# Two token tiles' output products inside the last attention frame, and W_O's low parts on GpSimd

**Profile.** The page is one execution under the profiler, slowest core; times in us unless marked ns, Lnnn a source line. Parts: engine busy times, 40 slices in busy tenths (PEclk is TensorE's granted clock), DMA queues, the critical chain, the costliest instruction groups (busy, mean ns, idle before and its releaser), DMA issues.

```text
span 1925.4 us, 33285 instructions
## 1 busy us (share of the span) xinstructions
PE 1862.7 (97%) x9090; PEld 1535.3 (80%) x9090; DVE 1573.2 (82%) x2831; ACT 1206.3 (63%) x2381; POOL 983.5 (51%) x907
## 2 busy tenths in 40 slices
PE   7999999999999999999999999999986699999998
PEld 5888888888888888888888888878875588888886
DVE  4889899899999998989899999989898566645554
ACT  4777777777777777777777777777776112222221
POOL 1566565666666666656566666666656222211110
PEclk9999999999999999999999999999999799999999
DMA  4012021111110111101111111011131555401100
GB/s 131 23 39 50 23 50 28 46 39 45 34 50 23 51 34 39 50 23 51 28 45 35 50 34 46 28 50 27 30 99 60 181 199 188 142 28 44 44 22 23
DMA packets 103000, 107.58 MB, mean 56 GB/s; under 512 B 16561, under 2 KB 73905, under 8 KB 100785
## 3 DMA queue, kind: packets, MB, share of 16 engines
q1 hardware_dynamic: 99824, 100.59, 17.5%
q0 software_dynamic: 1280, 4.20, 0.6%
q10 hardware_dynamic: 1728, 0.79, 0.2%
HBM read 80.25 MB, written 25.30 MB: 55 GB/s over the span
## 4 chain that ended last, share of the span: by engine, by line
PE 91%; DVE 4%; issue 2%; DMA 2%; ACT 1%; POOL 0%; SPq 0%; ACTq 0%; DVEq 0%; POOLq 0%
PE bank L783 9%; PE bank L785 9%; PE bank L784 9%; PE bank L849 7%; PE bank L815 6%; PE bank L816 6%; PE bank L814 6%; PE bank L851 6%; PE bank L850 6%; PE bank L1414 3%; PE bank L1415 3%; PE bank L1154 3%; PE bank L1155 3%; PE bank L1156 3%; PE bank L1398 3%; PE bank L1399 3%
## 5 line engine op out<-in xcount | busy, mean ns | idle before, releaser
L527 POOL TENSOR_TENSOR lo_odd<-p_odd,p_hi 128x512 fp32r<-128x512 f32 (+1 forms) x352 | 394.8, 1133 | 298.2 <-DVE bank L724 117.8
L527 POOL TENSOR_TENSOR lo_even<-p_even,p_hi 128x512 fp32r<-128x512 f32 (+3 forms) x288 | 325.6, 1141 | 229.0 <-ACT p_hi L543 91.0
L783 PE MATMUL bank<-x_hi,w_hi 128*128 128x512 f32 x768 | 321.7, 419 | 13.2 <-DVE x_lo L638 9.7
L694 DVE TENSOR_TENSOR top<-bank,top 128x512 f32<-128x512 f32 (+2 forms) x528 | 308.8, 585 | 10.1 <-ACT p_odd L543 5.1
L785 PE MATMUL bank<-x_hi,w_lo 128*128 128x512 f32 x768 | 303.2, 395 | 0.0
L784 PE MATMUL bank<-x_lo,w_hi 128*128 128x512 f32 x768 | 302.7, 394 | 0.0
L849 PE MATMUL bank<-p_hi,v_hi 128*128 128x512 f32 (+3 forms) x640 | 250.0, 391 | 7.5 <-POOL lo_odd L527 3.3
L851 PE MATMUL bank<-p_hi,v_lo 128*128 128x512 f32 (+3 forms) x640 | 233.9, 366 | 0.0
L815 PE MATMUL bank<-q_lo,k_hi 128*128 128x512 f32 (+3 forms) x640 | 233.1, 364 | 0.0
L814 PE MATMUL bank<-q_hi,k_hi 128*128 128x512 f32 (+3 forms) x640 | 232.5, 363 | 0.6 <-DVE top L694 0.6
L816 PE MATMUL bank<-q_hi,k_lo 128*128 128x512 f32 (+3 forms) x640 | 233.0, 364 | 0.0
(11 more groups left out here) (122 smaller groups left out, 3983.7 us busy)
## 6 DMA issues: line engine op xcount, KB each, us to landing
rinv_all<-rinv_scratch SPq DMA_DIRECT2D x64, 256.0 KB, 3.9
z_scratch<-z_raw SPq DMA_DIRECT2D x64, 256.0 KB, 2.3
zt_raw<-z_scratch SPq DMA_DIRECT2D x16, 1024.0 KB, 4.8
x_raw<-in_xT SPq DMA_DIRECT2D x4, 1024.0 KB, 6.8
f_raw<-in_w SPq DMA_DIRECT2D x16, 256.0 KB, 4.4
f_raw<-in_w2T SPq DMA_DIRECT2D x16, 256.0 KB, 2.5
wo_raw<-in_wo SPq DMA_DIRECT2D x8, 512.0 KB, 3.3
x_t<-in_x SPq DMA_DIRECT2D x16, 256.0 KB, 4.9
```

Of the source, the lines that this page charges most:

```text
L527: pool.tensor_tensor(slot(s, n, True)[:, 0:w], slot(s, n)[:, 0:w], p_hi[:, n % PRING, 0:w].bitcast(F32), ALU.subtract).then_inc(lo_done, 1)
L783: nc.tensor.matmul(out[:], w_hi[:, col, c, :], x_hi[:, c, blk], start=(c == 0), stop=False)
```

**Old kernel.**

| what | us |
|---|---|
| time, median of 3 runs (lowest to highest) | 1927.23 (1926.72 to 1927.53) |
| the profiled execution's own time | 1927.07 |
| its span in the profile | 1925.4 |
| PE busy over the span | 1862.7 (97%) |
| DVE (VectorE) busy | 1573.2 (82%) |
| ACT (ScalarE) busy | 1206.3 (63%) |
| POOL (GpSimd) busy | 983.5 (51%) |
| from 1420 to 1640 us: W_O's low parts (128x1024) on DVE | 8, 12.9 in all, 1.616 each |
| from 1420 to 1640 us: low part of a tile's z (zt_lo, 128x2048) on DVE | 14, 2.446 each |
| from 1420 to 1640 us: high part of a tile's z (zt_hi) on ACT | 14, 1.913 each |

**Reference program.**

```python
q, k, v = (einsum('bpd,hde->bphe', x, W) + b for W, b in ...)
attn = softmax(where(causal, q @ k / sqrt(128), -1e5))          # per head
z    = einsum('bkhe,bhqk->bqhe', v, attn)
out  = einsum('bqhe,hed->bqd', z, W_O) + b_O                    # output projection
x    = layernorm(x + out)
scale = mean(abs(w)); w_q = sign(w) * (abs(w) >= 0.7 * scale)   # w1, w2
x    = layernorm(x + gelu(x @ w1_q.T + b1) @ w2_q.T + b2)
```

**Patch.** In the last frame all items of the tail get new positions: the parts of W_O are split from position 2.4 on, one every 2.05 positions, with the low part on GpSimd in place of VectorE; z of tiles 0, 1 and 2 is loaded and split in the frame (tile 3's load is issued there); the products of tiles 0 and 1 (2 x 16 heads) follow from position 10.2 on, one head every 0.6 positions. The sum of the absolute weights, x of the first two tiles, b_O and the first piece of the feed-forward weights come in the frame too. The projection stage loses its loop over pairs of tiles and is written out; its results go round four PSUM banks in place of two, and the feed-forward stage takes its banks in another order. `f_raw2` and `r_t` change places in memory, and VectorE waits for the last z store ahead of its first tile.

```diff
+TAIL_TILES = 2
+TAIL = dict(wo=2.4, wo_step=2.05, wo_next=1.8, zt=(10.0, 17.9, 25.9), fill=10.2, step=0.6, thr=14.0)
 def last_frame(heads, parts):
-    extra = [(0.2, ("wo_load", 0)), (0.3, ("wo_load", 1)), (0.4, ("zt_load",))]
+    extra = [(0.2, ("wo_load", 0)), (0.3, ("wo_load", 1)), (0.4, ("bo_load",)), (0.5, ("zt_load", 0))]
     for n in range(parts):
-        extra.append((3.0 + 2.9 * n, ("wo_split", n)))
+        at = TAIL["wo"] + TAIL["wo_step"] * n
+        extra.append((at, ("wo_split", n)))
         if n + 2 < parts:
-            extra.append((3.3 + 2.9 * n, ("wo_load", n + 2)))
-    extra.append((10.5, ("zt_split",)))
-    extra += [(12.5 + 1.3 * h, ("fill", h)) for h in range(heads)]
+            extra.append((at + TAIL["wo_next"], ("wo_load", n + 2)))
+    for i, at in enumerate(TAIL["zt"]):
+        extra += [(at, ("zt_split", i)), (at + 1.0, ("zt_load", i + 1))]
+    extra += [(TAIL["thr"], ("thr",)), (13.0, ("ft_load", 0)), (22.0, ("x_load", 0)), (22.5, ("x_load", 1))]
+    extra += [(TAIL["fill"] + TAIL["step"] * n, ("fill", n // heads, n % heads)) for n in range(heads * TAIL_TILES)]
...
     # GpSimd, in the frame
+                elif kind == "wo_split":
+                    tail["wo_lo_part"](pool, n)
     # ScalarE, in the frame
                 elif kind == "zt_split":
-                    act.wait_ge(s_full, NT * H)
-                    zt_hi_part(act)
+                    if n == 0:
+                        act.wait_ge(s_full, NT * H)
+                    if n == 1:
+                        act.wait_ge(pv_done, NT * H - NT + TILE_OF[7] + 1)
+                    tail["zt_hi_part"](act, n)
     # VectorE, in the frame
-                elif kind == "wo_split":
-                    wo_lo_part(dve, n)
                 elif kind == "zt_split":
-                    zt_lo_part(dve)
+                    tail["zt_lo_part"](dve, n)
+                elif kind == "thr":
+                    dve.wait_ge(f_summed, 2 * H)
+                    tail["sum_parts"](dve)
     # TensorE, in the frame
+                elif kind == "thr":
+                    ...
+                    tail["sum_total"](pe)
...
 # projection stage
-    out_ps = banks[0:2]
+    out_ps = banks[0:4]
+    def ft_load(sp, i):
+        if i:
+            sp.wait_ge(ternary, i)
+        ...
     def sync(sp, before_last):
-        ...  (loop over pairs: zt of i + 1, x of i, weights of i)
+        for s in before["z_stored"]:
+            sp.wait_ge(s, before["stores"])
+        for i in range(TILES):
+            if i + 1 < TILES:
+                ft_load(sp, i + 1)
+            if i + 2 < TILES:
+                x_load(sp, i + 2)
+            if len(TAIL["zt"]) < i + 3 < TILES:
+                zt_load(sp, i + 3)
+    def zt_hi_part(act, i):
+        act.wait_ge(z_loaded, i * 16 + 16)
+        if i >= 2:
+            act.wait_ge(out_full, i - 1)
+        nc.scalar.activation(zt_hi[i % 2][:], zt_raw[:], ACT.Copy).then_inc(z_hi_ready, 1)
     def scalar(act, before_last):
-        act.wait_ge(before["pv_done"], before["all_tiles"])
-        ...  (for tile i: zt_hi of i + 1, root of i)
+        for i in range(TILES):
+            if i == TILES - 1:
+                before_last()
+            if i >= TAIL_TILES and i + 1 < TILES:
+                zt_hi_part(act, i + 1)
+            if i + 1 < TILES:
+                root_of(act, i)
     def vector(dve, before_last):
         dve.wait_ge(before["pv_done"], before["all_tiles"])
+        for s in before["z_stored"]:
+            dve.wait_ge(s, before["stores"])
+        for i in range(TILES):
+            ...
+            if i >= TAIL_TILES and i + 1 < TILES:
+                zt_lo_part(dve, i + 1)
             ...  (as before: add x and bias, statistics, ternary part i, normalise)
     def tensor(pe, before_last):
+        for i in range(TAIL_TILES, TILES):
+            if i == TILES - 1:
+                before_last()
+            for h in range(H):
+                head_product(pe, i, h)
 # feed-forward stage
-    acc, up = banks[0:3] + banks[6:7], banks[4:6]
-    tp = [banks[3], banks[7]] + up
+    acc, up = banks[0:4], banks[4:6]
+    tp = banks[6:8] + up
```

More of the change, by code:

```diff
@@ L178, in first_frame @@
     return frame(True, False, [(3.0, ("x", 2)), (8.0, ("x", 3))])
+TAIL_TILES = 2
+TAIL = dict(wo=2.4, wo_step=2.05, wo_next=1.8, zt=(10.0, 17.9, 25.9), fill=10.2, step=0.6, thr=14.0)
 def last_frame(heads, parts):
-    extra = [(0.2, ("wo_load", 0)), (0.3, ("wo_load", 1)), (0.4, ("zt_load",))]
-    per = heads // parts
+    extra = [(0.2, ("wo_load", 0)), (0.3, ("wo_load", 1)), (0.4, ("bo_load",)), (0.5, ("zt_load", 0))]
     for n in range(parts):
-        extra.append((3.0 + 2.9 * n, ("wo_split", n)))
+        at = TAIL["wo"] + TAIL["wo_step"] * n
+        extra.append((at, ("wo_split", n)))
         if n + 2 < parts:
-            extra.append((3.3 + 2.9 * n, ("wo_load", n + 2)))
-    extra.append((10.5, ("zt_split",)))
-    extra += [(12.5 + 1.3 * h, ("fill", h)) for h in range(heads)]
+            extra.append((at + TAIL["wo_next"], ("wo_load", n + 2)))
[3 more added lines that the diff above has]
+    extra += [(TAIL["fill"] + TAIL["step"] * n, ("fill", n // heads, n % heads)) for n in range(heads * TAIL_TILES)]
     return frame(False, True, extra)
@@ L361, in attention_stage @@
     bank_ring = [n % SBANKS for n in pair_tiles]
+    TILE_OF = {n: max(i for i in range(NT) if slot_ring[(H - 1) % 2 * NT + i] == n) for n in range(EVEN)}
     def slot(parity, i, lo=False):
@@ L405, in more_heads, with sync @@
         return head.reg is not None or head.add + n < H
-    def sync(sp, wo_load, zt_load):
+    def sync(sp, tail):
         for g in range(GROUPS):
@@ L459, in run, with gpsimd @@
                         sp.wait_ge(unit_full, len(UNITS) * H)
-                    wo_load(sp, n)
+                    tail["wo_load"](sp, n)
+                elif kind == "bo_load":
+                    tail["bo_load"](sp)
                 elif kind == "zt_load":
-                    sp.wait_ge(z_stored[0], 16 * (2 * (H - 1) + 1))
-                    zt_load(sp)
+                    if n % GROUPS == 0:
+                        sp.wait_ge(z_stored[n // GROUPS % 2], 16 * (2 * (H - 1) + n // GROUPS // 2 + 1))
+                    tail["zt_load"](sp, n)
+                elif kind == "ft_load":
+                    sp.wait_ge(s_full, NT * H)
+                    tail["ft_load"](sp, n)
+                elif kind == "x_load":
+                    sp.wait_ge(pv_done, NT * H - NT + TILE_OF[EVEN - 1] + 1)
+                    tail["x_load"](sp, n)
         for_heads(sp, run)
-    def gpsimd(pool):
+    def gpsimd(pool, tail):
         pool.memset(ident[:], 0.0).then_inc(consts, 1)
@@ L536, in run, with scalar @@
                                        rinv_all[:].rearrange("e (p j) -> e j p", p=P), ALU.mult).then_inc(z_normed, 1)
+                elif kind == "wo_split":
+                    tail["wo_lo_part"](pool, n)
         for_heads(pool, run)
-    def scalar(act, wo_hi_part, zt_hi_part):
+    def scalar(act, tail):
         def hi_part(out, src, bias=None):
@@ L624, in run, with vector @@
                 elif kind == "wo_split":
-                    wo_hi_part(act, n)
+                    tail["wo_hi_part"](act, n)
                 elif kind == "zt_split":
-                    act.wait_ge(s_full, NT * H)
-                    zt_hi_part(act)
+                    if n == 0:
[3 more added lines that the diff above has]
+                    tail["zt_hi_part"](act, n)
         for_heads(act, run)
-    def vector(dve, wo_lo_part, zt_lo_part):
+    def vector(dve, tail):
         def x_part(g, cs=slice(0, C)):
@@ L754, in run, with tensor @@
                                       ).then_inc(f_summed, 1)
-                elif kind == "wo_split":
-                    wo_lo_part(dve, n)
                 elif kind == "zt_split":
-                    zt_lo_part(dve)
+                    tail["zt_lo_part"](dve, n)
+                elif kind == "thr":
+                    dve.wait_ge(f_summed, 2 * H)
+                    tail["sum_parts"](dve)
         for_heads(dve, run)
-    def tensor(pe, fill):
+    def tensor(pe, tail):
         pe.wait_ge(consts, 9)
@@ L857, in run @@
                     last.then_inc(tsum_full, 1)
+                elif kind == "thr":
+                    pe.wait_ge(top_ready, GROUPS * H)
+                    pe.wait_ge(qk_lo, len(QK) * H)
+                    pe.wait_ge(v_lo_ready, GROUPS * H)
+                    tail["sum_total"](pe)
                 elif kind == "fill":
-                    if n == 0:
+                    if n == 0 and it[2] == 0:
                         pe.wait_ge(copied, NT * H)
                         pe.wait_ge(max_done, len(MAXED) * H)
-                    fill(pe, n)
+                    tail["head_product"](pe, n, it[2])
         for_heads(pe, run)
@@ L869, in attention_stage @@
         pv_done=pv_done, all_tiles=NT * H, z_normed=z_normed, all_groups=GROUPS * H,
```

(205 more changed lines are left out.)

**Outcome.** The edit hardly moved the run time (+0.33%).

The kernel after took 1932.83 us (median of 9 runs, 1931.05 to 1938.47), the kernel before 1927.23 us (9 runs): ratio 1.0033, 95% interval 1.0024 to 1.0041. It is slower by some 6 us. The profiled execution of after took 1933.37 us, its span is 1931.6 us, against 1925.4 us before.

The account below looks back on a forecast made before the run. VectorE was taken to set the last attention frame's pace, PE that of later tiles. Tile 3 16 us earlier, the frame's 2 us included, less some 3 us of slow restart, gave -13 us: 1914 us, range 1902 to 1925.

Parts of the forecast that it names:

- later tiles stay bound by PE: Tiles after tile 3: PE would keep setting their pace, so the gain at tile 3 would last; sum -13 us.
- The frame's end: End of the last attention frame: 2 us later, at 1490 us.
- GpSimd's share: Last attention frame: W_O's 8 low parts at 2.8 us each, 22 us, bring GpSimd from 46.5 to 69 us.
- VectorE's: Last attention frame: loses W_O's low parts (12.9 us), gains two zt_lo splits (2.45 us each): 8 us less work.
- have room: Last attention frame: PE's 17 us of idle time would take tile 1's 48 products, some 10.4 us.
- From the frame's end to tile 3: Projection start: last z store, tile 0, weights' load, tile 1 and its splits, tile 3 at 1515 us.
- the next weight piece's load: Projection, between VectorE's tile 0 and tile 1: the load would take 5 us.
- Tile 3: Projection: its products would start near 1515 us, where before they would start near 1531, 16 us earlier.
- The restart at the lower clock: PE after the gap ahead of tile 3: the lower clock would take back some 3 of the 16 us.
- the forecast 13: Whole kernel: -13 us, to 1914 us.
- The rival named in the prediction: GpSimd's W_O parts at 4.9 us each, 39 us in all: frame grows 20 us, kernel 1931 us; slower 0.08.

**Why the prediction was wrong.**

**The main cause: one transfer that came to stand behind another in its queue.** The change rewrote the order in which SP issues the projection's transfers, and the load of x1, the first 512 normalised rows that the feed-forward stage transposes on PE ahead of tile 15, slipped from ahead of the last weight piece's load to behind it. That piece waits for VectorE's ternary part of tile 14, so the load was issued at 1660.04 us; PE had ended tile 14 at 1656.03, stood 10.82 us and restarted at the lower clock. The late load alone, put into the kernel before, cost 12.1 us (1927.22 to 1939.30). With the load put back ahead in the kernel after, the median went from 1933.38 to 1922.21 us on the same chip; an earlier set of executions gave 1926.96, only 5.9 us under the first measurement of the kernel after (1932.83). So with the load early the change came out 0.2% faster than before in one set (ratio 0.9978, interval 0.9969 to 0.9988) and even in the other (0.9996, 0.9986 to 1.0007); with it late, it is 0.3% slower in both. The prediction's step that failed is "later tiles stay bound by PE": it held for tiles 3 to 14, 10.88 us each as before apart from the restart, and fell ahead of the last one, whose transfers the prediction left out. The full change shows it, in lines that the shortened diff leaves out: the call that issues this load stood ahead of the last tile's loads and came to stand behind the whole loop.

**The frame's end was mis-sized.** The prediction let the last attention frame end 2 us later; the copy of the last z came 10.4 us later (1488.18 before, 1498.61 after), of which 0.8 us stood already ahead of the frame. GpSimd's share was well estimated: 69 us foretold, 68.2 measured between 1420 and 1499.5, with the W_O parts at 2.43 us for an estimate of 2.8. VectorE's was not: it was to lose 8 us of work and lost 2.8 (64.09 to 61.28); its `zt_lo` took 2.86 us each there for an estimate of 2.45. The step that failed is that PE's 17 us of idle time "have room" for tile 1's 48 products. Of these 17 us, 9.75 lay ahead of PE's first product of tile 0 (20.95 us busy from 1420 to 1450.7) and 7.75 behind it (29.75 busy from 1450.7 to 1488.2), and the new products, an estimated 10.4 us, all stood behind it. There PE was busy 42.33 us of 44.8 after the change, and GpSimd, with the W_O parts, 41.87. Relieving either alone left the other full: with the W_O parts back on VectorE the frame ended at 1498.2 us, with tile 1's products moved behind the frame at 1497.7 us. Ahead of it, ScalarE stood 4.32 us for W_O's third part, which the new positions had moved up, where it had not waited before. The prediction had no term for the order of the items. How the 10 us divide between these is not shown by a run.

**What was right.** From the frame's end to tile 3 the prediction gave 25 us (1490 to 1515) and 24.1 were measured (1498.61 to 1522.74), by the path that it named: VectorE's first tile held by the last z store, and tile 1's root on ScalarE ahead of tile 3's split. Sizes within it were off and made up for each other: the next weight piece's load took 3.5 us for an estimate of 5 and ended together with tile 0's normalisation, and tile 1's ternary part (`w_t`) took 2.15 us where tile 0's took 1.28. Tile 3 was forecast at 1515 and started at 1522.74, which is the frame's error. The restart at the lower clock was forecast at 3 us and took 2.7 (9.3 us ahead at tile 3's start, 6.6 at tile 14's end). So by tile 14 the change had 6.6 us of the forecast 13, and the late load then cost 12.7.

**The rival named in the prediction**, GpSimd's parts at 4.9 us each, gave 1931 us, near the measured time, and was not what happened: the parts took 2.43 us.

In sum, from the two traces: 6.6 us gained up to tile 14, less 10.5 us more of waiting, less 1.7 us of slower transposes, less some 0.5 us of slow products behind them, is 6.1 us lost, and the spans differ by 6.2.

**What to carry to other kernels.**

When a change reorders a queue that issues transfers, list for each transfer what the one ahead of it waits for: a load whose data were ready long before is still late behind one that waits for the current step. Look in the trace at every border between stages, not only at the one that the change is about. Idle time summed over a whole stage is not room for more work: ask where in the stage it lies, whether the added work falls there, and whether another engine is full there. An item that waits for a transfer and moves up in an in-order queue holds back everything behind it.

**What the runs showed of the hardware that was not expected.**

VectorE's subtraction of two 128x2048 tiles in SBUF takes 2.29 us in the projection. In one execution it took 8.88 us, while GpSimd ran four subtractions and a fifth's rest back to back, and it ended 2.15 us after GpSimd fell still; in another execution of the same kernel it took 2.90 us, and GpSimd's two subtractions took 4.58 us in place of 2.5. Executions of that kernel lay between 1919.57 and 1930.54 us; with W_O's low parts on VectorE, and pauses on GpSimd, between 1921.97 and 1926.63. Only one long execution was profiled, and the kernel after, with GpSimd's parts placed alike, lay between 1930.11 and 1934.28 us on the same chip, so that this is the cause of the whole spread is not shown. The Trainium skill, page "SBUF — State Buffer", section "Who interferes with whom", states that a VectorE instruction with two SBUF inputs contends with a GpSimd instruction that reads SBUF. The traces agree in that the instructions of either engine took longer while the other's ran; the page has whoever issues first hold the shared port for its whole instruction, and here VectorE's subtraction, which began while one of GpSimd's ran, seems to have waited through several of them, not one.

The load of x1, 1 MB, took 6.95 us in the kernel before and 6.77 in the kernel after, but 8.33 to 10.06 us in the four profiles with the early load, where a load of x is issued half a microsecond ahead of it; PE still waited 1.9 to 3.7 us there, in place of 0.3 before. That the load of x is the reason is not shown.
